# ScalarE instead of VectorE adds the epsilons to the layer-norm variances in the first FFN

## The chip, the cores and the metric

The kernel runs on one core of a Trainium2 chip. The metric is the device time of one execution in microseconds (us). The engines named here are TensorE (PE), VectorE (DVE), ScalarE (ACT), GpSimd (POOL) and SyncE (SP), which only issues transfers. Each engine works through its own instructions strictly in order, and semaphores tie the engines together.

## The reference

The input x has 4 x 2048 rows of 512 values. Three residual blocks follow one another; `spectral` is one and the same function in the first and third block.

```
def layernorm(v, eps=1e-5):  (v - mean) / sqrt(var + eps)

x = x + 0.5 * (real(ifft(fft(layernorm(x)) @ w)) + bias)      # first FFN
u = layernorm(layernorm(x)) * w1 + b1                          # the second norm belongs to the middle block
x_mid = layernorm(x) + S4D(u)      # causal convolution in time, per channel
x = x + x_mid + gelu(layernorm(x_mid)*w2+b2 @ fc1.T + b) @ fc2.T + b
x = x + 0.5 * (real(ifft(fft(layernorm(x)) @ w)) + bias)      # last FFN
```

The spectral product is one real matrix of 512 x 512, which the kernel builds at its start. Two norms in a row need two numbers from one variance v: 1/sqrt(v + eps) and, since the first norm divides the variance by (v + eps), a power of (1 + eps) v + eps * eps.

## The kernel before

The rows make 64 tiles of 128 rows, in 16 groups of four tiles. The kernel has a preparation (to about 100 us), the first FFN (about 100 to 384 us), a convolution stage, and a long last stage with the middle FFN and the last FFN. The change touches the first FFN alone.

There each engine runs its own list of work slot by slot; one slot is one tile, and four slots (j = 0 to 3) make a step g, one group. An engine does in slot (g, j) pieces of work that belong to different tiles, named by their distance d from tile 4g + j. For one slot they are, in the order in which the engine does them:

- TensorE: transposes of the next tile's z (L1750, four), then the product of this tile (L1758, twelve matmuls, and L1765 for the bias).
- ScalarE: L913 takes the next tile's transposed z out of PSUM (first half of a float16 split); L919 normalizes z two tiles ahead; L889 (`pair_up`) writes u of tile d = -8 into the big store; L932 (`u_high`) takes the first half of u of tile d = -7; in slot j = 1 L936 copies the four rstd values; L943 (`u_norm`) normalizes u of tile d = -5.
- VectorE: L1346 adds the product to x (tile d = -1); L1318 makes the second half of z; L1354 takes the statistics of the new x; and `u_low_part` (L1325) makes the second half of u of tile d = -7, after ScalarE's `u_high`. In slot j = 0 it also aggregates the statistics of group g - 1 of the new x (`x1_aggr`) and, after two more statistics (L1189), those of group g + 1 of the input (`x_aggr`), both at L1176, and adds the epsilons: L1302 and L1303 for the first, L1182 for the second, at the slot's end. In slot j = 1 it forms the shifts (L1310, L1312, L1200).
- GpSimd: L687 and L691 multiply and add the weights of u (tile d = -6); in slot j = 0 also the powers -1/2: L703 for x1 (waits for `x1_var`) and L643 for x (waits for `x_var`).

SyncE stores a finished group of x and loads the input three groups ahead. The load overwrites a buffer that ScalarE has read to the end, so it waits for u of the whole group before:

```
def load(g, quad, q):
    sp.wait_ge(u_norm, 4 * g)
    sp.sem_inc(gate, 1)
    sp.wait_ge(x1_stored[(q - 1) % 4], 16 * ((quad if q else quad - 1) + 1))
    sp.dma_start(xbuf[(q - 1) % 4], rows(x, g + 3)).then_inc(x_loaded[(q - 1) % 4], 16)
```

These are L449 to L452. The `u_norm` that load(g) waits for is the L943 of slot (g + 1, 0). Behind load(12), the last one, SyncE issues four transfers (L438) that copy the convolution's taps sixteen times in DRAM. After the last three stores it waits for these copies and loads taps from them (L482); TensorE's convolution (L1809) starts with those.

Of the kernel before, what the change touches and what calls it, by code (L numbers as in the profile page):

```python
# [22 lines left out]
ALU = mybir.AluOpType  # L23
ACT = mybir.ActivationFunctionType
# [14 lines left out]
GT = 4  # L39
# [17 lines left out]
EPS = 1e-5  # L57
# [9 lines left out]
def build(nc, x, wr, wi, ffn_bias, fc1t, fc2t, fc1b, fc2b, n1w, n1b, n2w, n2b, dskip, mixt, log_tau, log_dt,  # L67
# [9 lines left out]
    with ExitStack() as ctx:  # L77
# [23 lines left out]
        mv = sb("mv", [P, 2, GT, 2], F32)  # L101
        bn = sb("bn", [P, 2, GT, 6], F32)
        va = sb("va", [P, 14, GT], F32)
# [159 lines left out]
        x_bn, x_aggr, x_var, x_rstd, x_coef = [sem(n) for n in ("x_bn", "x_aggr", "x_var", "x_rstd", "x_coef")]  # L263
# [63 lines left out]
        def is_first(g):  # L327
            return isinstance(g, int) and g == 0
# [43 lines left out]
        def at_least(eng, semaphore, value):  # L372

            if not (isinstance(value, int) and value <= 0):
                eng.wait_ge(semaphore, value)
# [430 lines left out]
        def _(act):  # L806
# [75 lines left out]
            def pair_up(t):  # L882
                if isinstance(t.n, int) and t.n == 0:
                    for n in range(3):
# [5 lines left out]
                               pairs[t.j % 2].bitcast(F32).rearrange("p (b c o) -> p b c o", b=BLOCKS, o=1),  # L890
                               ACT.Copy).then_inc(u_paired, 1)

            def slot(g, quad, q, j):
                early = (g, j) if isinstance(g, int) else None
                if early == (-1, 3):
                    w1_mixed_high(0, 1, S3)
                if early == (0, 0):
                    w1_mixed_high(0, 2, N2)
                    w1_mixed_high(0, 3, S4)
                    w1_scale(1, range(2))  # L900
                if early == (0, 1):
                    w1_scale(1, range(2, 4))
                if early == (0, 3):
                    w1_mixed_high(1, 0, S1)
                    w1_mixed_high(1, 1, S3)
                if early == (1, 0):
                    w1_mixed_high(1, 2, N2)
                    w1_mixed_high(1, 3, S4)
                t = Tile(g, quad, q, j, 1)
                if t.real:  # L910
                    act.wait_ge(zt_psum, t.n + 1)
                    at_least(act, ffn_psum, t.n - 1)
                    act.activation(zt[:, t.j % 2, 0, :, :].rearrange("p k t -> p (k t)"), bank(t.j % 2), ACT.Copy)\  # L913
                       .then_inc(zt_high, 1)
                t = Tile(g, quad, q, j, 2)
                if t.real:
                    act.wait_ge(x_coef, t.g + 1)
                    at_least(act, zt_psum, t.n - 3)
                    act.activation(ring[:, t.j, :], xbuf[t.q][:, t.j, :], ACT.Identity,  # L919
                                   scale=va[:, X_RSTD[t.q % 2], t.j:t.j + 1],  # L920
                                   bias=va[:, X_SHIFT[t.q % 2], t.j:t.j + 1]).then_inc(z_ready, 1)
                t = Tile(g, quad, q, j, -8)
                if t.real:
                    pair_up(t)
                t = Tile(g, quad, q, j, -7)
                if t.real:
                    if in_drain(t.n):
                        act.wait_ge(u_drained, t.n - DRAIN + 1)
                    else:
                        act.wait_ge(u_done, t.n + 1)  # L930
                    at_least(act, u_paired, t.n - 1)
                    act.activation(high_half(t.j), uring[:, t.j, :], ACT.Copy).then_inc(u_high, 1)  # L932
                t = Tile(g, quad, q, j, -5)
                if t.real and t.j == 0:
                    act.wait_ge(x1_rstd, t.g + 1)
                    act.activation(alpha1[:, bass.ds(4 * t.g, GT)], va[:, U_RSTDS[t.q % 2], :], ACT.Copy)\  # L936
                       .then_inc(alpha_kept, 1)
                if t.real:
                    act.wait_ge(u_coef, t.g + 1)
                    at_least(act, u_low, t.n - 3)  # L940
                    if isinstance(t.n, int) and t.n == 0:
                        act.wait_ge(block_stored[0], 16)
                    act.activation(uring[:, t.j, :], xbuf[t.q][:, t.j, :], ACT.Identity,  # L943
                                   scale=va[:, U_RSTDS[t.q % 2] + 1, t.j:t.j + 1],
                                   bias=ubias[:, t.q % 2, t.j:t.j + 1]).then_inc(u_norm, 1)
                if isinstance(g, int) and (g, j) == (1, 0):
                    act.wait_ge(prep_pe, E["bias3"])
                    act.activation(b1n_row.rearrange("o (b n) -> o b n", b=4), psum[0:1, 4:8, :], ACT.Copy)\
                       .then_inc(prep_a, 1)
            each_tile(act, slot)  # L950


# [121 lines left out]
        def _(dve):  # L1074
# [104 lines left out]
            def variance(chain, aggr_done, var_done, var_out, g):  # L1179

                dve.wait_ge(aggr_done, g + 1)
                dve.tensor_scalar(var_out, mv[:, chain, :, 1], EPS, None, ALU.add).then_inc(var_done, 1)  # L1182
# [7 lines left out]
                if GT - 1 in some:  # L1190
                    ins.then_inc(x_bn, 1)

            def x_variance(g):
                at_least(dve, x_rstd, g)
                variance(0, x_aggr, x_var, va[:, 0, :], g)

            def x_shift(g, q):

                dve.wait_ge(x_rstd, g + 1)
# [47 lines left out]

            x_stats(Tile(0, 0, 0, 0, 0), range(GT))
            aggregate(0, x_bn, x_aggr, 0)
            x_variance(0)  # L1250

            def m_whole(i):

# [40 lines left out]
            done(dve.scalar_tensor_tensor(out=m_flat[:, 1, :], in0=m_src, scalar=scale(S_M), in1=m_flat[:, 0, :],  # L1294
                                          op0=ALU.mult, op1=ALU.subtract), "mlow")


            def x1_variances(g):

                dve.wait_ge(x1_aggr, g + 1)  # L1300
                at_least(dve, x1_rstd, g)
                dve.tensor_scalar(va[:, U_VARS, :], mv[:, 1, :, 1], EPS, None, ALU.add)  # L1302
                dve.tensor_scalar(va[:, U_VARS + 1, :], mv[:, 1, :, 1], 1.0 + EPS, EPS * EPS, ALU.mult, ALU.add)\  # L1303
                   .then_inc(x1_var, 1)

            def u_coefs(g, q):
                dve.wait_ge(x1_rstd, g + 1)
# [33 lines left out]
            def slot(g, quad, q, j):  # L1341
# [18 lines left out]
                if j == 0:  # L1360
                    following = after.real and not is_first(after.g)
                    if before.real:
                        aggregate(1, x1_bn, x1_aggr, before.g)
                        x1_variances(before.g)
                    if following:
                        x_stats(after, [2, 3])
                        aggregate(0, x_bn, x_aggr, after.g)
                    drained(Tile(g, quad, q, j, -6))
                    u_low_part(split)
                    if following:  # L1370
                        x_variance(after.g)
                elif j == 1:
                    if before.real:
                        u_coefs(before.g, before.q)
                    if after.real and not is_first(after.g):
                        x_shift(after.g, after.q)
                    drained(Tile(g, quad, q, j, -6))
                    u_low_part(split)
                else:
                    drained(Tile(g, quad, q, j, -6))  # L1380
                    u_low_part(split)
                    if j == 3 and later.real:
                        x_stats(later, [0, 1])
# [587 lines left out]
```

## Time and profile before

| | |
|---|---|
| three timed runs | 2060.41, 2063.37 and 2063.47 us, median 2063.37 us |
| the profiled execution | span 2059.4 us from its first to its last instruction; no time of its own is listed beside the span |
| busy over the span | PE 1892.3 us (92%), DVE 1379.5 (67%), ACT 918.5 (45%), POOL 966.9 (47%) |
| busy from 236 to 252 us (first FFN, 16 us) | DVE 14.43, PE 13.12, POOL 12.54, ACT 12.37 us |

The span begins with the first instruction and ends with the last; a timed run also holds what lies around it. The busy shares of the whole span are an average over four stages with different limits, and in the first FFN they differ from those of the rest.

### The profile page before, as it was taken

How to read it: one execution, taken by the hardware profiler on the slowest of the kernel's cores; microseconds unless marked ns; L12 is line 12 of the kernel's file. 1: busy time of each engine (PE TensorE's matmuls, PEld its weight loads, DVE VectorE, ACT ScalarE, POOL GpSimd, SP SyncE). 2: the span in 40 equal slices, each digit the busy share in tenths (PEclk: the TensorE clock that was granted, in tenths of full speed). 3: DMA queues.
4: the chain of work that ended last, by engine and by line, in shares of the span. 5: the costliest groups of instructions: out<-in, count | busy, mean ns of one | idle time of the engine just before them, and what ended most of it. 6: DMA issues, size and time to landing. Idle time of an engine off the chain costs nothing.

```text
span 2059.4 us, 34609 instructions
## 1 busy us (share of the span) xinstructions
PE 1892.3 (92%) x12416; PEld 1188.8 (58%) x12416; DVE 1379.5 (67%) x2392; ACT 918.5 (45%) x1525; POOL 966.9 (47%) x674
## 2 busy tenths in 40 slices
PE   7888878199847999999999999999999999999999
PEld 6443334077636566575756657576665756656574
DVE  4789999468884666656576665666656566665663
ACT  3577778355644234242533424244332424433250
POOL 0688778254434254343535434254443525444351
PEclk9999999599988999999999999999999999999999
DMA  7153333359993323233231322323133222313321
GB/s 256 62 185 123 122 123 154 145 147 307 260 340 77 62 57 78 56 76 86 63 66 53 78 67 73 77 62 68 51 78 78 81 59 62 72 54 70 77 42 42
DMA packets 282957, 210.63 MB, mean 102 GB/s; under 512 B 193059, under 2 KB 227491, under 8 KB 280996
## 3 DMA queue, kind: packets, MB, share of 16 engines
q1 hardware_dynamic: 282788, 208.35, 37.0%
q8 instruction: 111, 1.82, 0.4%
q14 instruction: 58, 0.47, 0.1%
HBM read 103.97 MB, written 66.56 MB: 83 GB/s over the span
## 4 chain that ended last, share of the span: by engine, by line
PE 77%; DVE 9%; issue 4%; SPq 3%; DMA 3%; ACT 2%; POOL 2%; another core or an unknown queue 0%; DVEq 0%; ACTq 0%; POOLq 0%
PE psum L1895 32%; PE psum L1851 29%; PE psum L1758 9%; PE psum L1809 3%; SPq L445 2%; DVE bn L1189 2%; PE psum L1721 1%; PE psum L1800 1%; DVE arena L1346 1%; PE psum L1818 1%; DVE ring L1396 1%; DVE va L1182 1%; DMA taps<-taps_copies 1%; POOL arena L663 1%; DVE taps L1318 1%
## 5 line engine op out<-in xcount | busy, mean ns | idle before, releaser
L1895 PE MATMUL psum<-arena 128*128 128x512 f16 x3072 | 668.3, 379 | 0.0
L1851 PE MATMUL psum<-arena 128*128 128x256 f16 x5376 | 598.1, 273 | 40.2 <-DMA arena<-taps 33.6
L1851 PEld LDWEIGHTS psum<-arena 128*128 128x128 f16 x5376 | 525.1, 98 | 116.5 <-issue 42.4
L1895 PEld LDWEIGHTS psum<-arena 128*128 128x128 f16 x3072 | 300.6, 98 | 355.6
L1758 PE MATMUL psum<-m_parts,taps 128*128 128x512 f16 x1536 | 358.6, 390 | 46.4 <-DVE taps L1318 43.3
L778 POOL TENSOR_SCALAR arena<-ring,sc 128x512 f16<-128x512 f32 x192 | 297.9, 1563 | 152.8 <-ACT ring L1032 147.7
L1758 PEld LDWEIGHTS psum<-m_parts,taps 128*128 128x128 f16 x1536 | 151.0, 100 | 227.2 <-issue 67.3
L643 POOL TENSOR_TENSOR va<-va,mhalf 128x4 f32<-128x4 f32 x47 | 48.2, 1025 | 470.8 <-DVE va L1182 470.3
L1046 ACT ACTIVATE ring<-psum 128x256 f32<-128x256 f32 x96 | 36.8, 383 | 355.1 <-PE psum L1851 344.7
L1616 DVE SCALAR_TENSOR_TENSOR arena<-ring,sc,arena 128x512 f16<-128x512 f32 x192 | 177.7, 925 | 11.8 <-POOL arena L778 11.8
L778 POOL TENSOR_SCALAR arena<-spare,sc 128x512 f16<-128x512 f32 x64 | 99.2, 1562 | 182.5 <-ACT spare L1032 180.5
L1032 ACT ACTIVATE ring<-ring,b1p,sc 128x256 f32<-128x256 f32 x192 | 135.1, 704 | 52.9 <-DVE ring L1611 43.6
L746 POOL TENSOR_TENSOR ring<-ring,spare 128x512 f32<-128x512 f32 x64 | 88.9, 1390 | 117.7 <-DVE ring L1396 117.7
L1000 ACT ACTIVATE arena<-arena,va 128x512 f32<-128x512 f32 x64 | 50.3, 810 | 201.7 <-DVE arena L1504 201.7
L1567 DVE SCALAR_TENSOR_TENSOR arena<-psum,sc,arena 128x512 f32<-128x512 f32 x64 | 47.7, 745 | 134.1 <-PE psum L1895 134.0
L1809 PEld LDWEIGHTS psum<-arena,taps 128*128 128x128 f16 x1536 | 106.2, 169 | 46.0 <-issue 25.4
L1809 PE MATMUL psum<-arena,taps 128*128 128x64 f16 x1536 | 105.1, 227 | 29.6 <-DMA taps<-taps_copies 29.6
L1560 DVE SCALAR_TENSOR_TENSOR arena<-psum,sc,arena 128x512 f32<-128x512 f32 x64 | 48.1, 751 | 115.1 <-PE psum L1758 115.0
L965 ACT ACTIVATE arena<-psum,sc 128x512 f32 (+1 forms) x64 | 77.7, 1215 | 70.2 <-PE psum L1818 70.2
L762 POOL TENSOR_TENSOR arena<-arena,b1s 128x512 f32<-128x512 f32 x64 | 100.9, 1606 | 15.4 <-DVE arena L1504 15.4
L1611 DVE TENSOR_TENSOR ring<-psum,ring 128x256 f32<-128x256 f32 x96 | 40.7, 424 | 77.8 <-PE psum L1851 77.7
L1396 DVE TENSOR_TENSOR_SCAN ring<-spare,psum 128x512 f32<-128x512 f32 x64 | 77.6, 1214 | 20.3 <-PE psum L1800 19.9
(192 smaller groups left out, 2457.0 us busy)
## 6 DMA issues: line engine op xcount, KB each, us to landing
arena<-in_x SPq DMA_DIRECT2D x16, 1024.0 KB, 7.3
x_scratch<-arena SPq DMA_DIRECT2D x16, 1024.0 KB, 5.3
taps<-taps_copies SPq DMA_DIRECT2D x64, 256.0 KB, 4.2
y_scratch<-arena SPq DMA_DIRECT2D x32, 512.0 KB, 6.1
arena<-y_scratch SPq DMA_DIRECT2D x15, 1024.0 KB, 6.0
arena<-x_scratch SPq DMA_DIRECT2D x15, 1024.0 KB, 5.5
out<-arena SPq DMA_DIRECT2D x15, 1024.0 KB, 4.4
taps<-taps_copies SPq DMA_DIRECT2D x64, 128.0 KB, 4.9
```

The lines of the kernel that those rows point to most:

```text
L746: pool.tensor_tensor(ring[:, i, :].rearrange("p (c t) -> p c t", c=OC), ring[:, i, :].rearrange("p (c t) -> p c t", c=OC), mix_s[:, bass.d ...
L762: pool.tensor_tensor(rbuf[par][:, j, :], rbuf[par][:, j, :], fc2_bias, ALU.add)\
L778: pool.tensor_scalar(hid[:, 0, p if lower else HP + p, :], h32[p % 3][:, 0 if lower else 1, :], scale(S_H), None, ALU.mult).then_inc(h_hig ...
L965: act.activation(stage[:, bass.ds((o - blk * (BLK // OC)) * OC, OC), :], bank(4 + i).rearrange("p (c t) -> p c t", c=OC), ACT.Copy, scale= ...
L1000: act.activation(ybuf[:, j, :], ybuf[:, j, :], ACT.Identity, scale=va[:, 1, j:j + 1], bias=va[:, 2, j:j + 1]).then_inc(z2_ready, 1)
L1032: act.activation(h32[p % 3][:, 0 if lower else 1, at], src, ACT.Gelu, scale=scale(C_W1), bias=b1p[:, p:p + 1] if lower else b1p[:, HP + p: ...
L1396: dve.tensor_tensor_scan(ring[:, i, :], carry[:, :], bank(i), 0.0, ALU.mult, ALU.add)\
L1616: dve.scalar_tensor_tensor(out=hid[:, 1, hc, :], in0=h32[p % 3][:, 0 if lower else 1, :], scalar=scale(S_H), in1=hid[:, 0, hc, :], op0=ALU ...
L1758: last = pe.matmul(dst, act_parts[:, a, k, :], m_parts[:, b, k, :], start=(n == 0), stop=(n == 3 * KC - 1 and not bias))
L1809: pe.matmul(bank(4 + i)[:, c * TILES:(c + 1) * TILES], taps[:, i, :, a, c], u_part(o, b, c, TILES), start=(c == 0 and n == 0), stop=False, ...
L1851: last = pe.matmul(chain(p), w1_sb[i][:, a, k, p * P:(p + 1) * P], gt[:, 4 * i + 2 * b + k, :], start=start and n == 0, stop=stop and n == ...
L1895: last = pe.matmul(bank(4 + j % 2), hid[:, a, hc, j * P:(j + 1) * P], w2_sb[:, b, hc, :], start=(p == 0 and not lower and n == 0), stop=(p ...
```

## The change

The three small additions leave VectorE. ScalarE does them, as Copy with an immediate scale and bias, in slot j = 0, between L919 (normalization of z) and `pair_up`. It waits for the first aggregate, writes both variances of x1 and signals `x1_var`; then it waits for the second aggregate, writes the variance of x and signals `x_var`. The very first group, ahead of the slots, keeps its addition on VectorE. All other work stays in its order.

```diff
+            def variances(before, after):
+                if before.real:
+                    act.wait_ge(x1_aggr, before.g + 1)
+                    at_least(act, x1_rstd, before.g)
+                    act.activation(va[:, U_VARS, :], mv[:, 1, :, 1], ACT.Copy, bias=EPS)
+                    act.activation(va[:, U_VARS + 1, :], mv[:, 1, :, 1], ACT.Copy, scale=1.0 + EPS, bias=EPS * EPS)\
+                       .then_inc(x1_var, 1)
+                if after.real and not is_first(after.g):
+                    act.wait_ge(x_aggr, after.g + 1)
+                    at_least(act, x_rstd, after.g)
+                    act.activation(va[:, 0, :], mv[:, 0, :, 1], ACT.Copy, bias=EPS).then_inc(x_var, 1)
...
                                    bias=va[:, X_SHIFT[t.q % 2], t.j:t.j + 1]).then_inc(z_ready, 1)
+                if j == 0:
+                    variances(Tile(g, quad, q, j, -GT), Tile(g, quad, q, j, GT))
                 t = Tile(g, quad, q, j, -8)
                 if t.real:
                     pair_up(t)
...
                     if before.real:
                         aggregate(1, x1_bn, x1_aggr, before.g)
-                        x1_variances(before.g)
                     if following:
                         x_stats(after, [2, 3])
                         aggregate(0, x_bn, x_aggr, after.g)
                     drained(Tile(g, quad, q, j, -6))
                     u_low_part(split)
-                    if following:
-                        x_variance(after.g)
```

On ScalarE, in slot (3, 0) and the beginning of (3, 1), the rows before were these (with the semaphores each waits for):

```order
L913 ACTIVATE taps<-psum 128x512 [waits ffn_psum,zt_psum]
L919 ACTIVATE ring<-arena,va 128x512 [waits zt_psum,x_coef]
L889 ACTIVATE arena<-spare 128x512 [waits u_low]
L932 ACTIVATE taps<-taps 128x512 [waits u_paired,u_done]
L943 ACTIVATE taps<-arena,ubias,va 128x512 [waits u_low,u_coef]
L913 ACTIVATE taps<-psum 128x512 [waits ffn_psum,zt_psum]
```

The same place in the changed kernel, where the old L913, L919, L932 and L943 are lines 926, 932, 947 and 958:

```order
L926 ACTIVATE taps<-psum 128x512 [waits ffn_psum,zt_psum]
L932 ACTIVATE ring<-arena,va 128x512 [waits zt_psum,x_coef]
L898 ACTIVATE va<-mv 128x4 [waits x1_rstd,x1_aggr]
L899 ACTIVATE va<-mv 128x4
L904 ACTIVATE va<-mv 128x4 [waits x_rstd,x_aggr]
L889 ACTIVATE arena<-spare 128x512 [waits u_low]
L947 ACTIVATE taps<-taps 128x512 [waits u_paired,u_done]
L958 ACTIVATE taps<-arena,ubias,va 128x512 [waits u_low,u_coef]
L926 ACTIVATE taps<-psum 128x512 [waits ffn_psum,zt_psum]
```

Three small instructions with waits for VectorE's two aggregates now stand ahead of L889, `u_high` and `u_norm` of that slot. On VectorE, in slot (3, 0) from the addition of the product on, the rows before were:

```order
L1346 SCALAR_TENSOR_TENSOR arena<-psum,sc,arena 128x512 [waits ffn_psum]
L1318 TENSOR_TENSOR taps<-psum,taps 128x512 [waits zt_high]
L1354 BN_STATS bn<-arena 128x6 [waits x1_ready]
L1176 BN_AGGR mv<-bn 128x2 [waits x1_bn]
L1176 BN_AGGR mv<-bn 128x2 x3
L1302 TENSOR_SCALAR va<-mv 128x4 [waits x1_rstd,x1_aggr]
L1303 TENSOR_SCALAR va<-mv 128x4
L1189 BN_STATS bn<-arena 128x6 x2
L1176 BN_AGGR mv<-bn 128x2 [waits x_bn]
L1325 TENSOR_TENSOR taps<-taps 128x512 [waits u_high]
L1182 TENSOR_SCALAR va<-mv 128x4 [waits x_aggr,x_rstd]
```

And in the changed kernel, where L1346, L1318, L1354, L1176, L1189 and L1325 are lines 1349, 1321, 1357, 1191, 1204 and 1328:

```order
L1349 SCALAR_TENSOR_TENSOR arena<-psum,sc,arena 128x512 [waits ffn_psum]
L1321 TENSOR_TENSOR taps<-psum,taps 128x512 [waits zt_high]
L1357 BN_STATS bn<-arena 128x6 [waits x1_ready]
L1191 BN_AGGR mv<-bn 128x2 [waits x1_bn]
L1191 BN_AGGR mv<-bn 128x2 x3
L1204 BN_STATS bn<-arena 128x6 x2
L1191 BN_AGGR mv<-bn 128x2 [waits x_bn]
L1328 TENSOR_TENSOR taps<-taps 128x512 [waits u_high]
```

The three additions are gone from VectorE; the last row, which waits for ScalarE's `u_high` of this slot, now follows the aggregate that ScalarE waits for ahead of that `u_high`.

## Rows read from the trace of the kernel before

**Rows 1.** TensorE's timeline: start, us, engine, line, operation, shapes, count [idle before <-releaser]
```profile
215.22 4.03 PE L1758 MATMUL psum<-m_parts,taps 128*128 128x512 f16 x12 [2.72 <-DVE taps L1318]
...
219.48 0.83 PE L1750 MATMUL psum<-ident,ring 128*128 128x128 f32 x4
...
411.91 1.68 PE L1809 MATMUL psum<-arena,taps 128*128 128x64 f16 x24 [23.60 <-DMA taps<-taps_copies]
```

**Rows 2.** Waits of SyncE's queue, whole span: us in total, times, longest
```profile
SPq L450 <- ACT taps L943: 9.4, 12, 1.8
...
SPq L482 <- DMA taps_copies<-taps_scratch: 4.0, 1, 4.0
```

**Rows 3.** SyncE's timeline, one load, then the last load and the copies
```profile
209.85 0.39 SPq L452 DMA_DIRECT2D arena<-in_x  x1
...
316.92 0.38 SPq L452 DMA_DIRECT2D arena<-in_x  x1
317.35 3.19 SPq L438 DMA_DIRECT2D taps_copies<-taps_scratch  x4
...
401.44 6.17 SPq L482 DMA_DIRECT2D taps<-taps_copies  x8
```

**Rows 4.** Busy us (x instructions) by engine in a stretch, granted clock, DMA share, GB/s
```profile
364.00:380.00 16.00, 0.00 (x0) 0.00 (x0) 10.65 (x24) 12.85 (x18) 8.12 (x6) 0.58 0.25 110
```

**Rows 5.** VectorE's timeline, L1182 in step 2 and in step 13
```profile
123.46 1.23 DVE L1182 TENSOR_SCALAR va<-mv 128x4 f32<-128x4 f32 x1
...
319.92 1.23 DVE L1182 TENSOR_SCALAR va<-mv 128x4 f32<-128x4 f32 x1
```

**Rows 6.** VectorE's timeline, step 7 and the beginning of step 8
```profile
211.75 0.38 DVE L1176 BATCH_NORM_AGGREGATE mv<-bn 128x2 f32<-128x6 f32 x4 [0.16 <-DVE bn L1189]
212.05 0.70 DVE L1325 TENSOR_TENSOR taps<-taps 128x512 f16<-128x512 f32 x1
212.64 1.23 DVE L1182 TENSOR_SCALAR va<-mv 128x4 f32<-128x4 f32 x1
213.78 0.74 DVE L1346 SCALAR_TENSOR_TENSOR arena<-psum,sc,arena 128x512 f32<-128x512 f32 x1
...
215.64 0.67 DVE L1310 SCALAR_TENSOR_TENSOR ubias<-mv,va 128x4 f32<-128x4 f32 x1
...
223.38 1.07 DVE L1325 TENSOR_TENSOR spare<-taps,spare 128x512 f16<-128x512 f32 x1 [0.16 <-ACT spare L932]
...
229.62 0.38 DVE L1176 BATCH_NORM_AGGREGATE mv<-bn 128x2 f32<-128x6 f32 x4 [0.16 <-DVE bn L1189]
```

**Rows 7.** ScalarE's timeline, step 7
```profile
206.50 0.82 ACT L919 ACTIVATE ring<-arena,va 128x512 f32<-128x512 f32 x1
207.21 1.12 ACT L889 ACTIVATE arena<-spare 128x512 f32 x1
...
208.74 0.83 ACT L943 ACTIVATE taps<-arena,ubias,va 128x512 f32<-128x512 f32 x1
209.43 0.61 ACT L913 ACTIVATE taps<-psum 128x512 f16<-128x512 f32 x1
...
212.88 1.07 ACT L889 ACTIVATE arena<-taps 128x512 f32 x1 [2.13 <-DVE taps L1325]
...
214.52 0.18 ACT L936 ACTIVATE alpha<-va 128x4 f32 x1
216.34 0.81 ACT L943 ACTIVATE taps<-arena,ubias,va 128x512 f32<-128x512 f32 x1 [1.65 <-DVE ubias L1310]
...
220.48 0.58 ACT L913 ACTIVATE taps<-psum 128x512 f16<-128x512 f32 x1
...
223.89 0.59 ACT L913 ACTIVATE taps<-psum 128x512 f16<-128x512 f32 x1
```

**Rows 8.** GpSimd's timeline, step 7
```profile
212.10 1.74 POOL L691 TENSOR_TENSOR taps<-taps,b1s 128x512 f32<-128x512 f32 x1
```

**Rows 9.** The page's DMA issues: count, KB each, median us from issue to landing
```profile
arena<-in_x SPq DMA_DIRECT2D x16, 1024.0 KB, 7.3
```

More of the change, by code:

```diff
@@ L1191, in x_stats @@
                     ins.then_inc(x_bn, 1)
-            def x_variance(g):
-                at_least(dve, x_rstd, g)
-                variance(0, x_aggr, x_var, va[:, 0, :], g)
             def x_shift(g, q):
@@ L1249, in _ @@
             aggregate(0, x_bn, x_aggr, 0)
-            x_variance(0)
+            variance(0, x_aggr, x_var, va[:, 0, :], 0)
             def m_whole(i):
@@ L1295, in _ @@
                                           op0=ALU.mult, op1=ALU.subtract), "mlow")
[L1298 to L1304, printed above, removed]
             def u_coefs(g, q):
```

## The prediction

> **What bounds the kernel now.** I read the page first: TensorE is busy over nearly the whole span, but the change lies in the first FFN, so I went to the place where that stage hands over to the next and followed it back. The reader should see four things.
>
> First, in TensorE's timeline the convolution starts at 411.91, after TensorE has idled 23.60 us for taps from DRAM [rows 1]. Everything later hangs on that start. So the end of the first FFN itself is covered: the stage could end some 20 us later without moving it.
>
> Second, SyncE loads those taps at 401.44, when the four copies that it issued at 317.35 are done; it waited 4.0 us for exactly that [rows 2, 3]. So the time that counts is the moment at which the copies are issued. They stand behind load(12), issued at 316.92 in step 13, and each load waits for ScalarE's L943: 12 waits, 9.4 us together [rows 2]. In step 7 the load went out at 209.85, 0.28 us after L943 of the first slot ended at 208.74 + 0.83 = 209.57 [rows 3, 7].
>
> Third, the steps are even: L1182 stands at 123.46 in step 2 and at 319.92 in step 13, so eleven steps took 196.46 us, 17.86 us each [rows 5].
>
> Fourth, one step in detail. I call X the end of the second aggregation in slot j = 0: 211.75 + 0.38 = 212.13 in step 7, and 229.62 + 0.38 = 230.00 in step 8 [rows 6]. At X, ScalarE is ahead: it did L919 of slot 0 at 206.50, went on to L889 at 207.21 and L943 at 208.74, began slot 1 at 209.43, and only there waited, 2.13 us for VectorE's L1325 and then 1.65 us for L1310 [rows 7]. VectorE has no such pause in this part.
>
> **What the change takes away.** L1302 and L1303 are gone, two instructions of four columns ahead of X. The nearest row is L936 of that shape on ScalarE, 0.18 us, part of it beside its neighbour [rows 7]; I put the two at 0.15 us together (bounds 0 and 0.36), by which X itself comes sooner. L1182 is the bigger piece: from its start at 212.64 to L1346 at 213.78 it holds VectorE for 1.14 us [rows 6], for four values per partition. It ends at 213.87, and GpSimd's L691 ends at 212.10 + 1.74 = 213.84 [rows 8]. The Trainium skill, page "SBUF — State Buffer", section "SBUF: two separate sides", says that VectorE and GpSimd share a pair of ports under an exclusive lock, so that the later of the two stands still until the other is through; the trace agrees, 213.87 against 213.84. By that rule the lock could simply pass to the next VectorE instruction with two inputs in SBUF and the gain be nil; by the rows it would be 1.14 us.
>
> **What it adds.** ScalarE now stops after L919 of slot 0, at 207.2 in step 7, until X at about 212. What is queued behind those waits: L889, L932, L943 of this slot, then all of the next slots. Who waits for that: VectorE's L1325 of the same slot (it needs L932), GpSimd's weights, and SyncE's load (it needs L943). So from X on the step becomes one ring, which I add up.
>
> ScalarE part. From X to L889: a wake-up and one instruction of four columns; L936 of that shape lasts 0.18 [rows 7], and I take 0.2 (bounds 0.1 and 0.4). The two other small ones run while ScalarE waits anyway and cost nothing; without that cover they would be 0.2 to 0.4. L889 to the next L913: 209.43 - 207.21 = 2.22. Slot 1: 223.89 - 220.48 = 3.41, and 0.1 for L936, whose 0.18 overlaps its neighbour. Slot 2: 3.41. In slot 3 from L913 at 220.48 to VectorE's L1325 at 223.38, which waited for ScalarE's L932: 2.90 [rows 6, 7]. Sum 0.2 + 2.22 + 3.51 + 3.41 + 2.90 = 12.24 us.
>
> VectorE part. From that L1325 to the next X: 230.00 - 223.38 = 6.62 [rows 6]. In it L1325 took 1.07, where the one at 212.05 took 0.70: it, too, met a GpSimd instruction. In the ring GpSimd gets its u 5 us later relative to X and, per slot, does its two operations between two L1325, so I take the 0.37 off (bounds 0 and 0.37), and the 0.15 of L1302 and L1303. 6.10 us remain.
>
> The ring is 12.24 + 6.10 = 18.34 us against 17.86 now: **0.48 us more per step**. Two things checked against it. L1310 sits at X + 0.2 + 1.7 (L889 to L1325, 2.90 less 3.41 - 2.22) + 0.6 + 1.86 (213.78 to 215.64) = X + 4.4, or up to 0.8 later behind L691, and ScalarE wants it at X + 0.2 + 2.22 + 3.41 + 0.1 - 0.7 = X + 5.2: no wait, or a tenth. TensorE's product of the third slot took 4.03 us after 2.72 idle, and the transposes behind it end at 219.48 + 0.83 - 215.22 = 5.09 after its start [rows 1]; it would start near X + 4.3 and be ready near X + 9.4, where ScalarE's L913 stands at X + 9.3: 0 to 0.2 us. The 1.14 us of L1182 drop out: they lay on VectorE between X and a point where VectorE now waits for ScalarE.
>
> The load. Now it goes out at 209.85 - 212.13 = X - 2.28. After the change L943 of slot 0 starts 208.74 - 207.21 = 1.53 after L889, lasts 0.83, and the load follows 0.28 later: X + 0.2 + 1.53 + 0.83 + 0.28 = X + 2.84. That is **5.12 us later, once**, since only load(12) carries the copies. For the other loads it costs nothing: they land after about 7.3 us [rows 9], at X + 10.1, and VectorE first reads that input behind the L1325 at X + 12.2. That cover is 2 us; without it each step would pay the excess.
>
> The sum to the issue of the copies: eleven steps from step 2 to step 13, 11 x 0.48 = 5.3, less 0.15, plus 5.1: 10.3 us. Steps 0 and 1 I take as nothing: VectorE waits there for GpSimd's power, which is late from preparation work. The copies take as long as before (401.44 - 317.35 = 84.1 us), nothing ahead of 411.91 can absorb it, and the convolution starts 10.3 us later. The span becomes 2059.4 + 10.3 = 2069.7 us. The profiled execution has no time of its own beside its span; the span lies 4.0 us under the median of the three runs, and I add the shift to that median: 2063.4 + 10.3 = **2073.7 us**.
>
> Its own range: with the wake-up at 0.1 the ring is 18.24, and the shift 4.2 + 5.0 = 9.2, so 2072.6. With the wake-up at 0.4, L1325 still delayed by 0.37 and TensorE by 0.2, the ring is 19.11, the shift 13.8 + 5.0 = 18.8, so 2082.2.
>
> **The rivals.**
>
> Faster: VectorE, busy 90% of this stage, loses 1.14 + 0.15 = 1.29 us per step, and ScalarE's stop falls into time in which it waits anyway. Then eleven steps give 14.2 us, and if the load kept its place the time is 2049.2. The Trainium skill, page "Perfetto Trace Analysis", section "Optimizing Scalar/DVE Operations", points this way: with VectorE saturated, moving work to ScalarE may make sense. For it: ScalarE's 2.13 + 1.65 = 3.78 us of idle in each step. Against: it stops from 207.2 to X + 0.2, about 5 us. It decides from the point at which that stop is shorter than 3.78 us; it is not. Chance 5%.
>
> Covered: the copies end when they did before although they start later. For it: after 364 us the DMA engines are only 25% busy at 110 GB/s [rows 4], so the copies are not held by full engines, and started later they would run beside fewer loads and stores. Against: load(12) is the last load either way, and the same three stores run beside them. It needs copies that are 10 us of 84 shorter. The time is then 2063. Chance 6%.
>
> Ring only: load(12) is not what holds the copies, and only the longer steps count: 2063.4 + 5.2 = 2068.6. Against: SyncE issues in order, and 12 loads out of 12 waited for L943. Chance 6%.
>
> **How the numbers follow.** Forecast 83%, ring only 6%, covered 6%, faster 5%. About 0.2%, 4.1 us, is what a measurement of this kernel can tell from no change. Slower 89%, same 6%, faster 5%. The range runs from the ring-only case to just under the forecast's upper bound: 2068 to 2081.
>
> **What the profile after would show.** Per step: ScalarE's new L904 behind about 3 us of waiting for the first aggregate and 1.5 for the second; L889 in slot 1 and L943 in slot 1 without their 2.13 and 1.65; VectorE's L1325 in slot 0 waiting about 2 us for ScalarE; steps of 18.3 to 18.5 us. SyncE's last load near 327 instead of 316.92, right behind L943; the taps near 412; L1809 near 422, still after an idle stretch that ends with the taps. Later stages as long as before. The forecast is wrong if the steps are not longer than 17.86, if the load goes out ahead of X, or if the copies take clearly less than 84 us.

## The result and the profile after

The change costs time: 2080.90 us, median of four runs (2078.38 to 2082.32), against 2063.42 us of the kernel before (four runs, 2060.41 to 2065.05) beside it; ratio 1.0087, 95% interval 1.0073 to 1.0102. That is 17.5 us more by the medians where 10.3 were forecast, at the upper end of the range. The profiled execution has a span of 2079.5 us, 20.1 us more than that of before.

The rows that answer to those shown of before, beginning with SyncE's waits (us in total, times, longest) [rows 2]:

```profile
SPq L450 <- ACT taps L958: 65.4, 12, 5.6
...
SPq L482 <- DMA taps_copies<-taps_scratch: 3.6, 1, 3.6
```

SyncE's timeline, one load, then the last load, the copies and the taps [rows 3]:

```profile
202.40 0.39 SPq L452 DMA_DIRECT2D arena<-in_x  x1
...
332.03 0.38 SPq L452 DMA_DIRECT2D arena<-in_x  x1
332.47 2.57 SPq L438 DMA_DIRECT2D taps_copies<-taps_scratch  x4
...
414.75 5.79 SPq L482 DMA_DIRECT2D taps<-taps_copies  x7
```

L958 is the old L943, the normalization of u. The wait of each load for it grew from 9.4/12 = 0.8 to 5.5 us, and the last load went out 15.1 us later than before; the copies still follow it by 0.4 us.

VectorE's timeline, X (the end of the second aggregate) in steps 2 and 13 in place of L1182, which is gone from here, and behind them one slot 0, with X at 218.80 [rows 5, 6]:

```profile
124.42 0.38 DVE L1191 BATCH_NORM_AGGREGATE mv<-bn 128x2 f32<-128x6 f32 x4
...
218.42 0.38 DVE L1191 BATCH_NORM_AGGREGATE mv<-bn 128x2 f32<-128x6 f32 x4 [0.15 <-DVE bn L1204]
220.61 0.74 DVE L1328 TENSOR_TENSOR taps<-taps 128x512 f16<-128x512 f32 x1 [1.82 <-ACT taps L947]
221.24 0.74 DVE L1349 SCALAR_TENSOR_TENSOR arena<-psum,sc,arena 128x512 f32<-128x512 f32 x1
...
231.04 0.76 DVE L1328 TENSOR_TENSOR spare<-taps,spare 128x512 f16<-128x512 f32 x1 [0.85 <-ACT spare L947]
...
329.13 0.38 DVE L1191 BATCH_NORM_AGGREGATE mv<-bn 128x2 f32<-128x6 f32 x4 [0.15 <-DVE bn L1204]
```

X moves from 124.80 to 329.51 us in eleven steps: 18.61 us each. The 1.14 us of L1182 are gone, and VectorE waits 1.82 us for ScalarE in the same place.

ScalarE's timeline, the slot before and the same slot 0 [rows 7]:

```profile
209.90 0.60 ACT L926 ACTIVATE taps<-psum 128x512 f16<-128x512 f32 x1 [0.86 <-PE psum L1750]
...
217.13 0.20 ACT L898 ACTIVATE va<-mv 128x4 f32<-128x4 f32 x1 [2.52 <-DVE mv L1191]
217.24 0.19 ACT L899 ACTIVATE va<-mv 128x4 f32<-128x4 f32 x1
218.83 0.21 ACT L904 ACTIVATE va<-mv 128x4 f32<-128x4 f32 x1 [1.40 <-DVE mv L1191]
218.94 1.07 ACT L889 ACTIVATE arena<-spare 128x512 f32 x1
...
224.02 0.81 ACT L958 ACTIVATE taps<-arena,ubias,va 128x512 f32<-128x512 f32 x1
```

This is the stop that was forecast: two waits, then L889 0.14 us behind X, and no idle any more ahead of L958 in slot 1. The first row was not forecast: here ScalarE waits 0.86 us for TensorE.

TensorE's timeline, the product in question in two steps and the start of the convolution [rows 1]:

```profile
203.29 1.11 PE L1750 MATMUL psum<-ident,ring 128*128 128x128 f32 x4 [3.76 <-ACT ring L932]
204.20 4.93 PE L1758 MATMUL psum<-m_parts,taps 128*128 128x512 f16 x12
209.19 0.60 PE L1750 MATMUL psum<-ident,ring 128*128 128x128 f32 x4
...
222.48 1.12 PE L1750 MATMUL psum<-ident,ring 128*128 128x128 f32 x4 [3.62 <-ACT ring L932]
223.38 3.88 PE L1758 MATMUL psum<-m_parts,taps 128*128 128x512 f16 x12
...
425.04 1.69 PE L1809 MATMUL psum<-arena,taps 128*128 128x64 f16 x24 [22.52 <-DMA taps<-taps_copies]
```

The convolution starts 13.1 us later than before. Of [rows 4, 8, 9] little is new: from 364 to 380 us the DMA engines are 28% busy, GpSimd's L691 beside X ends at 220.39 where no VectorE instruction meets it, and the input lands 5.2 us behind its load in place of 7.3.

The rest of the 20.1 us lies where nothing was expected, in the last stage. I count it from TensorE's first output product (L1895) to the end. That product before and then after:

```profile
667.13 2.75 PE L1895 MATMUL psum<-arena 128*128 128x512 f16 x12
```

```profile
680.42 2.75 PE L1895 MATMUL psum<-arena 128*128 128x512 f16 x12
```

To the ends of the spans, 2059.4 and 2079.5, this is 1392.3 and 1399.1 us. A step of the stage (one store of output to the next) lasts 88.5 us on either side, except at five turns of its loop, where it lasts 89.7 to 90.5 us before and 90.1 to 92.6 us after. There TensorE is idle and the profile shows nothing that it waited for, which the waits of the stage call "issue" (us in total, times, longest). Before:

```profile
PE psum L1851 <- issue: 5.7, 5, 1.8
```

After:

```profile
PE psum L1851 <- issue: 9.5, 5, 2.4
```

One such turn in TensorE's timeline, before and then after:

```profile
1333.36 25.82 PE L1851 MATMUL psum<-arena 128*128 128x256 f16 x234 [0.96 <-issue]
```

```profile
1349.03 27.23 PE L1851 MATMUL psum<-arena 128*128 128x256 f16 x234 [2.43 <-issue]
```

The gap is longer, and the product behind it, the same 234 matmuls, lasts 1.41 us longer. The gaps are longer by 3.8 us in all; two of the five products behind them, this one and one of 27.54 us, make up most of the rest.

### The profile page after: what moved, and what is told of

It is laid out like the page before. It is cut to its first block, busy times and chain, and to the rows that moved or that the text cites. A ratio compares the mean times of both kernels' runs of the same rounds, so it can differ in the third digit from the quotient of the medians.

```text
span 2079.5 us, 34584 instructions
## 1 busy us (share of the span) xinstructions
PE 1901.0 (91%) x12395; PEld 1194.6 (57%) x12416; DVE 1350.7 (65%) x2345; ACT 922.5 (44%) x1572; POOL 950.5 (46%) x674
## 3 DMA queue, kind: packets, MB, share of 16 engines
q8 instruction: 111, 1.82, 0.4%
## 4 chain that ended last, share of the span: by engine, by line
PE 76%; DVE 8%; ACT 4%; issue 4%; DMA 3%; SPq 3%; POOL 1%; another core or an unknown queue 0%; ACTq 0%; DVEq 0%; POOLq 0%
PE psum L1895 32%; PE psum L1851 28%; PE psum L1758 9%; PE psum L1809 2%; SPq L445 2%; DVE bn L1204 2%; PE psum L1721 1%; PE psum L1800 1%; DMA taps<-taps_copies 1%; ACT ring L932 1%; ACT arena L889 1%; DVE ring L1396 1%; POOL arena L663 1%; PE psum L1818 1%; DVE arena L1349 1%
## 5 line engine op out<-in xcount | busy, mean ns | idle before, releaser
L1895 PE MATMUL psum<-arena 128*128 128x512 f16 x3072 | 668.3, 379 | 0.0
L1895 PEld LDWEIGHTS psum<-arena 128*128 128x128 f16 x3072 | 300.5, 98 | 355.7
L778 POOL TENSOR_SCALAR arena<-ring,sc 128x512 f16<-128x512 f32 x192 | 302.9, 1589 | 160.7 <-ACT ring L1047 156.8
L1758 PE MATMUL psum<-m_parts,taps 128*128 128x512 f16 x1536 | 362.6, 393 | 7.1 <-DVE taps L1321 6.4
L1758 PEld LDWEIGHTS psum<-m_parts,taps 128*128 128x128 f16 x1536 | 154.4, 101 | 186.3 <-issue 27.6
L1750 PE MATMUL psum<-ident,ring 128*128 128x128 f32 x256 | 43.6, 297 | 52.3 <-ACT ring L932 50.0
```

Source lines behind the costliest of these rows:

```text
L778: pool.tensor_scalar(hid[:, 0, p if lower else HP + p, :], h32[p % 3][:, 0 if lower else 1, :], scale(S_H), None, ALU.mult).then_inc(h_hig ...
L1758: last = pe.matmul(dst, act_parts[:, a, k, :], m_parts[:, b, k, :], start=(n == 0), stop=(n == 3 * KC - 1 and not bias))
L1895: last = pe.matmul(bank(4 + j % 2), hid[:, a, hc, j * P:(j + 1) * P], w2_sb[:, b, hc, :], start=(p == 0 and not lower and n == 0), stop=(p ...
```

## The experiments

Twelve kernels ran, each beside the kernel before. X is the end of the second aggregate, "steps" the eleven from step 2 to step 13, "copies last" the time from their issue to that of the taps' load, "last stage" as above. From the profiles (us):

| kernel | X, step 2 | X, step 13 | per step | copies issued | copies last | convolution | last stage |
|---|---|---|---|---|---|---|---|
| before | 122.95 | 319.41 | 17.86 | 317.35 | 84.1 | 411.91 | 1392.3 |
| before_again | 126.32 | 322.83 | 17.86 | 320.77 | 84.4 | 415.40 | 1391.9 |
| after | 124.80 | 329.51 | 18.61 | 332.47 | 82.3 | 425.04 | 1399.1 |
| after_again | 122.55 | 325.79 | 18.48 | 328.75 | 82.3 | 421.44 | 1397.3 |
| late_copies | 124.35 | 320.76 | 17.86 | 325.78 | 80.6 | 416.77 | 1391.9 |
| x1_only | 126.21 | 323.61 | 17.95 | 324.99 | 83.0 | 417.80 | 1394.7 |
| pe_fill | 126.31 | 328.54 | 18.38 | 331.52 | 82.1 | 424.00 | 1392.6 |
| slot1 | 126.52 | 316.53 | 17.27 | 314.18 | 84.7 | 409.25 | 1396.4 |

**late_copies**: the kernel before, with the copies held until ScalarE has normalized one more tile of u than the last load waits for.

```
 load(GROUPS - 4, QUADS - 1, 0)
+sp.wait_ge(u_norm, 4 * (GROUPS - 4) + 1)
+sp.sem_inc(gate, 1)
 for i in range(4):
     copy_taps(i)
```

> The kernel before with one wait more: SyncE holds the four copies of the taps until ScalarE has normalized the first u of the next group, 7.4 us later than before (216.34 + 0.81 against the load at 209.85, in step 7's times). Nothing else changes. If the issue of the copies is what the convolution waits for: steps unchanged at 17.86 us, TensorE's L1809 some 7.4 us later, time 7.4 us longer (+0.36%). If the copies end when they did before (the rival that the shift is covered): no change.

Measured: 2064.89 us, ratio 1.0011 (1.0000 to 1.0021). The copies go out 7.5 us behind the last load in place of 0.4, last 80.6 us in place of 84.1, and the convolution starts 4.9 us later, 1.3 of which the stage was late anyway. So in this profile half of a shift of the copies reaches the convolution, and the other half is absorbed; the prediction had it that "nothing ahead of 411.91 can absorb it". The time grew by 2.15 us, not by 7.4.

**x1_only**: the changed kernel, with x's epsilon (L904) back on VectorE.

```
-    if after.real and not is_first(after.g):
-        act.wait_ge(x_aggr, after.g + 1)
-        at_least(act, x_rstd, after.g)
-        act.activation(va[:, 0, :], mv[:, 0, :, 1], ACT.Copy, bias=EPS).then_inc(x_var, 1)
...
     u_low_part(split)
+    if following:
+        at_least(dve, x_rstd, after.g)
+        variance(0, x_aggr, x_var, va[:, 0, :], after.g)
```

> One part of the change alone: ScalarE writes the two variances of x1, VectorE keeps the addition L1182 for x at the end of slot 0. ScalarE then stops only until the first aggregate, about 3.3 us, less than the 3.78 us that it idles in each step before. By the ring: steps stay at 17.9 us (0.1 either way), the load goes out about 3.3 us later once, time 3 to 4 us over the kernel before. If instead the three small instructions on ScalarE themselves were dear: steps longer by two thirds of what the whole change costs, some 0.5 us each, and 8 us or more in time.

Measured: 2068.36 us, ratio 1.0023 (1.0015 to 1.0032), 5.6 us over the kernel before and not 3 to 4; the last stage, 2.4 us longer, accounts for the excess. ScalarE stops only for the first aggregate, 1.7 us ahead of X. The step grows by 0.09 us, the copies go out at X + 1.4 in place of X + 3.0 (after) and X - 2.1 (before). The second wait is what makes the step longer; the first one already costs most of the load.

**pe_fill**: the changed kernel, with 14 matmuls into a bank that nobody reads, in slot 2, so that TensorE does not idle ahead of the next product.

```
+if j == 2 and not (isinstance(g, int) and not 2 <= g < GROUPS):
+    for _ in range(14):
+        pe.matmul(bank(7), m_parts[:, 0, 0, 0:P], m_parts[:, 0, 0, :], start=True, stop=True)
```

> The whole change, and TensorE runs 14 more matmuls that nothing reads at the start of each third slot, in the 3.6 us in which it idles there. If the steps of 19.2 to 19.6 us come from TensorE's slow product after that idle (3.88 us for twelve against 2.75, then ScalarE 0.86 us idle for the transposes): all products take 2.75 us, all steps 18.2 to 18.4 us, and the time is some 3 to 4 us under the changed kernel. If those long steps come from something else (the lock between VectorE and GpSimd, the small instructions): the steps stay uneven, and the time is that of the changed kernel.

Measured: 2071.52 us, ratio 1.0035 (1.0022 to 1.0048), 9.4 us under the changed kernel (6.6 under its repeat, below) and not 3 to 4. In the profile none of the 48 products L1758 of steps 2 to 13 lasts over 2.75 us; in the changed kernel nine last 3.7 to 5.2 us. The rows give the length of the stretch, busy us (x instructions) of TensorE, its weight loads, VectorE, ScalarE and GpSimd, then the granted clock of TensorE, DMA share and GB/s; the changed kernel from the idle stretch through the slow product to the next:

```profile
199.50:203.20 3.70, 0.03 (x1) 0.00 (x0) 1.88 (x5) 3.56 (x7) 3.70 (x4) 0.81 0.08 28
204.20:209.10 4.90, 4.90 (x13) 1.84 (x13) 3.94 (x8) 4.84 (x9) 3.13 (x3) 0.55 0.54 196
209.60:212.40 2.80, 2.80 (x15) 1.32 (x14) 1.83 (x3) 2.50 (x4) 2.06 (x2) 1.00 0.00 0
```

And pe_fill at the same product:

```profile
204.40:207.20 2.80, 2.77 (x14) 1.18 (x13) 2.80 (x7) 2.80 (x6) 1.85 (x2) 1.00 0.85 311
```

Behind 3.76 us of idle TensorE runs the product at a granted clock of 0.55, near the lower of its two levels, 1.2 GHz; kept busy, it runs it at 1.00, 2.4 GHz. The steps come to 18.38 us on average: the ring, forecast at 18.34. So the slow product is worth 2.5 us of the eleven steps (1.0 against the repeat). Another 6.5 us (4.7 against the repeat) came from the last stage, in which these matmuls do not occur.

**slot1**: the changed kernel, with ScalarE's three instructions one slot later.

```
-if j == 0:
-    variances(Tile(g, quad, q, j, -GT), Tile(g, quad, q, j, GT))
+if j == 1:
+    variances(Tile(g, quad, q, 0, -GT), Tile(g, quad, q, 0, GT))
```

> The same three additions on ScalarE, but one slot later: between the normalization of z and the pairing of u in slot 1, where ScalarE before the change waits 2.13 us anyway and where both aggregates are there within 1.5 us. By the ring: ScalarE's stop costs nothing, L943 of slot 0 and with it the load keep their place, and VectorE's 1.14 + 0.15 us per step become a gain: steps of 16.6 to 16.9 us, copies 11 to 14 us sooner, time 11 to 14 us under the kernel before. If the cost of the change came from the instructions or from lost lock order and not from where ScalarE stands: slower than before here too.

Measured: 2059.41 us, ratio 0.9982 (0.9972 to 0.9992), the right sign and under a third of the size. ScalarE's longer waits from 120 to 340 us (us in total, times, longest), first the changed kernel:

```profile
ACT va L898 <- DVE mv L1191: 30.1, 12, 2.9
ACT va L904 <- DVE mv L1191: 16.6, 12, 1.4
ACT taps L926 <- PE psum L1750: 3.0, 4, 0.9
```

And slot1:

```profile
ACT va L904 <- DVE mv L1191: 16.8, 12, 1.4
ACT arena L889 <- DVE taps L1328: 6.1, 13, 0.5
```

The wait for the first aggregate is all but gone and no product of TensorE is slow; the steps are 17.09 us in the rule, 17.27 on average, 0.59 less than before. Three things took the rest. The last stage is 1396.4. The steps from X of step 1 to that of step 3 took 16.98 and 18.65 us, where they took 15.26 and 17.79 before. And VectorE still stands behind GpSimd, as two of its rows in slot1 show, with GpSimd's operation beside the first, which ends at 217.81 where VectorE's ends at 217.83:

```profile
216.60 1.23 DVE L1211 SCALAR_TENSOR_TENSOR va<-mv,va 128x4 f32<-128x4 f32 x1
...
223.85 1.86 DVE L1328 TENSOR_TENSOR spare<-taps,spare 128x512 f16<-128x512 f32 x1 [0.60 <-ACT spare L947]
```

```profile
216.54 1.27 POOL L687 TENSOR_TENSOR taps<-taps,spare 128x512 f32<-128x512 f32 x1
```

L1211 is 0.15 us long alone. The Trainium skill, page "SBUF — State Buffer", section "SBUF: two separate sides", has the two engines exclude one another at a shared pair of ports; by that rule, with one VectorE instruction out of GpSimd's way, the wait can fall on another one that reads twice from SBUF, and these rows agree, 217.83 against 217.81.

**before_again** and **after_again**: both kernels as they are, once more.

> The kernel before once more, with nothing changed, for what one profile differs from the next of the same program. Theory program (what the last stage loses at the turns of its loop belongs to the program as it is laid out): the time from TensorE's first output product of that stage to the end is 1388 again, within 1 us, and the five turns lose 6.8 us again. Theory chance (those losses differ from run to run): the last stage comes out elsewhere by several us. Either way the eleven steps of the first FFN take 196.5 us, the copies 84.1 us, and the time is 2063, ratio 1.000; the preparation ahead of step 1 may come out up to 2 us longer than in the first profile, whose span was the shortest of all.

> The changed kernel once more, with nothing changed. Theory program: the last stage takes 1395 again, within 1 us, two of its five turns losing 4 us each, and the steps of the first FFN 18.6 us, with three or four long ones again; the time is 2080 to 2081, ratio 1.0085. Theory chance: the last stage comes back to 1388, and the time of this run to 2074 or so.

Measured: 2063.05 us, ratio 1.0005 (0.9995 to 1.0014), and 2078.10 us, ratio 1.0084 (1.0067 to 1.0100). The expectations count the last stage from TensorE's second group of output products, 3.9 us later than the table does. The last stage repeats within 0.4 us for the kernel before and 1.8 for the changed one, TensorE's idle of its turns being 4.3 (5.7) and 9.1 us (9.5). So most of it belongs to the program, not to chance, though for the changed kernel not within the 1 us that was expected: one of its turns lost 4 us in the repeat, two in the first profile. What does vary is the preparation: X of step 2 came at 122.95 and 126.32 with one program, at 124.80 and 122.55 with the other, so most of the 1.85 us between the first two profiles says nothing of the change. Only step 1, from its X to that of step 2, repeats: 15.26 and 15.24 us before, 15.81 and 15.68 after.

**after_dvepad**: the changed kernel, with 36 tiny memsets of VectorE behind the first FFN, where VectorE waits for the convolution.

```
+for n in range(36):
+    dve.memset(pad[:, n:n + 1], 0.0)
```

> The changed kernel with 36 tiny memsets of VectorE behind the first FFN, some 2 to 3 us of VectorE's time where it then waits for the convolution, so nothing of the work on the path is changed. Theory program (layout): the turns of the last stage lose another sum than 13.6 us, more or less by several us, while the first FFN, the copies and the convolution are those of the changed kernel; the time moves by as much from 2080.9. Theory work (the last stage is longer because it meets the later work of the first FFN, or because of what ScalarE does now): the turns lose 13.6 us again, and the time is 2081 within 1 us.

Measured: 2091.45 us, ratio 1.0142 (1.0126 to 1.0159). The steps are those of the changed kernel, 18.68 us; the last stage takes 1406.6 us. At each of its five turns TensorE is now held a second time, by VectorE:

```profile
PE psum L1854 <- issue: 9.6, 5, 2.1
PE psum L1854 <- DVE ring L1607: 8.2, 5, 2.3
```

And VectorE for its part waits there for nothing that the profile shows; its own waits of after_dvepad:

```profile
DVE va L1556 <- issue: 19.7, 5, 4.0
DVE ring L1600 <- issue: 8.6, 4, 2.2
```

In the changed kernel the first of these was 14.6 and the second did not occur. Thirty-six instructions, done hundreds of microseconds earlier, cost 7.5 us at turns that they have no part in (9.3 against the repeat). What differs there is the place of the later instructions in VectorE's program.

**before_actpad**: the kernel before, with 35 tiny instructions of ScalarE in the same place.

```
+for n in range(35):
+    act.activation(pad[:, n:n + 1], mhalf[:, 0:1], ACT.Copy)
```

> The kernel before with 35 tiny instructions of ScalarE behind the first FFN, 6 us of ScalarE's time in a stretch in which TensorE idles 23 us for the taps. Theory program (layout): steps of 17.86 us, copies and the convolution's start as in the kernel before, but the turns of the last stage's loop lose another sum than the 5.2 to 5.7 us that TensorE's own idle is there, as the changed kernel with VectorE's 36 memsets did; the time differs from 2063 by up to 10 us. Theory work: the last stage takes 1392 from TensorE's first output product to the end, as in both profiles of the kernel before, and the time is 2063.

Measured: 2062.88 us, ratio 0.9998 (0.9989 to 1.0007); last stage 1391.4, TensorE's idle at the turns 3.8 us. A miss for the theory in its plain form: not every shift of a program costs. A delay of ScalarE may be covered at these turns, which no run tests, so this does not refute the theory either.

**slot1_spread**: slot1, with the copies in 12 pieces behind the loads, pairs of 1020 KB in steps 1 to 3 and 12, single ones in between.

```
 for g in range(1, 4):
     store(g, 0, g)
     load(g, 0, g)
+    copy_taps(2 * g - 2, 2)
...
         load(4 * quad + q, quad, q)
+        copy_taps(4 * quad + q + 2)
...
-for i in range(4):
-    copy_taps(i)
+copy_taps(COPIES - 2, 2)
```

Here `copy_taps(i, n)` copies n pieces from piece i on (one without n), and the wait ahead of the taps' load counts all transfers; so it is in the next three kernels.

> The changed kernel with ScalarE's epsilons in slot 1 in place of slot 0, and the copies of the taps issued in 12 pieces, one or two behind each load from step 1 on, in place of four at the end. Theory late copies (the convolution's start is set by the copies' issue behind the last load, and only for that): the copies are done by the end of the first FFN or some us behind it, TensorE's wait of 20 us for the taps is mostly gone, the convolution starts near 388 to 392 in place of 409.25, and the time is 2059.4 - 18 = about 2041, ratio 0.989. Rival (the pieces are in the way of the loads, stores and reads of the first FFN, which then takes longer): the steps grow beyond 17.3 us, by up to 1 us each, and half or more of the gain is lost: 2050 or more.

Measured: 2054.07 us, ratio 0.9958 (0.9944 to 0.9971). TensorE's wait for the taps is gone, and two steps of 25 us take the gain back, as in VectorE's first:

```profile
181.49 1.28 DVE L1205 BATCH_NORM_STATS2 bn<-arena 128x6 f32<-128x512 f32 x2 [7.83 <-DMA arena<-in_x]
```

So both theories were right in part. That the pairs hold the loads is what the next three bear out: with single pieces no step is that long.

**before_thin**, **after_thin**, **slot1_thin**: the kernels before, changed and slot1, all with the same edit, 16 pieces of the copies: one behind each of the first eleven loads, three behind the last, and one behind each of two stores.

```
 for g in range(1, 4):
     store(g, 0, g)
     load(g, 0, g)
+    copy_taps(g - 1)
...
         load(4 * quad + q, quad, q)
+        copy_taps(4 * quad + q - 1)
...
-for i in range(4):
+for i in range(GROUPS - 5, COPIES - 2):
     copy_taps(i)
 for q in range(1, 4):
     store(GROUPS - 4 + q, QUADS - 1, q)
+    if q < 3:
+        copy_taps(COPIES - 3 + q)
```

> The kernel before with the copies of the taps in 16 pieces of 510 KB: one behind each of the first eleven loads, three behind the last, one behind each of two stores. Theory late copies: the copies are done before the first FFN ends, so the 23 us in which TensorE waits for the taps are gone, the convolution starts about 5 us behind its first product, near 389, and the time is 2063 - 23 = 2040, ratio 0.989. Rival (as with pairs of pieces, whose third and fourth steps took 25 us because a load had to stand behind them): the pieces hold loads, and one or more steps are longer by some us.

> The changed kernel with the same 16 pieces. With the copies out of the way the load's 5 us don't count any more, only the end of the first FFN. By the theory of the ring (0.4 us per ordinary step, 1 us in three or four of them that meet a slow product of TensorE, nothing absorbed by shorter copies) the convolution starts 8 to 10 us later than in the kernel before with the same pieces, and by the theory of the program's layout the last stage is 5 to 7 us longer: 2040 + 13 to 17 = 2053 to 2057. If the ring cost nothing without the load, it is 2040 to 2047.

> ScalarE's epsilons in slot 1 and the same 16 pieces. Steps of 17.1 to 17.3 us, no step of 25 us as with pairs, the convolution near 386 and the time 2059.4 - 23 = 2036, ratio 0.987, give or take the 4 us that the turns of the last stage differ by from program to program; with loads held by the pieces 2045 or more.

Measured: before_thin 2038.50 us, ratio 0.9880 (0.9865 to 0.9896); after_thin 2054.62, 0.9959 (0.9945 to 0.9973); slot1_thin 2036.87, 0.9871 (0.9856 to 0.9886). The last is the fastest, and both it and before_thin beat the two kernels of the case. The convolution now follows TensorE's first product there (L1804 here) without a wait, in before_thin:

```profile
386.15 4.20 PE L1804 MATMUL psum<-arena,to_state 128*128 128x512 f16 x12 [22.37 <-ACT arena L893]
390.19 1.66 PE L1813 MATMUL psum<-arena,taps 128*128 128x64 f16 x24
```

In after_thin:

```profile
399.42 4.50 PE L1804 MATMUL psum<-arena,to_state 128*128 128x512 f16 x12 [22.89 <-ACT arena L893]
403.75 1.63 PE L1813 MATMUL psum<-arena,taps 128*128 128x64 f16 x24
```

That the copies' issue set the start of the convolution is shown with this. The change still costs 16.1 us between the two: with the copies out of the way the end of the first FFN decides, which lies 13.3 us later, 2.1 of them before step 2 (1.6 ahead of X of step 1, where the preparation varies by itself), 6.7 in the eleven steps (18.47 us each) and 4.4 behind step 13. After_thin's last stage is 1393.5 us, TensorE's idle at the turns 6.3 us, with the same instructions of ScalarE, VectorE and TensorE as in the changed kernel; only SyncE's program differs. So what ScalarE does now does not by itself make the stage 1399 us long.

## Why the prediction was wrong

It was wrong by its size: slower was right, 10.3 us was not. By its own steps, from the two pairs of profiles in the table (before and after, then the repeats):

**The load: right.** The copies went out at X - 2.06 and go out at X + 2.96: 5.02 us in both pairs, forecast 5.1. The mechanism, ScalarE's L943 queued behind the wait for X, is the one in the rows.

**The ring: right, 0.1 us too long.** An ordinary step takes 18.23 to 18.42 us, most of them under 18.31, forecast 18.34. The lock's part held: in slot 3 L1328 takes 0.76 us (at 231.04) where L1325 took 1.07.

**TensorE's slow product: mis-sized.** It was bounded at 0 to 0.2 us per step from one row in which the product took 4.03 us [rows 1], the shortest of eight slow ones in that trace (4.03 to 4.44). With 3.4 to 3.8 us of idle ahead of it in place of 2.72, it takes up to 5.2, and each time that it takes 4.9 or more, ScalarE's L926 waits 0.7 to 1.0 us: three times in the first profile, 2.4 us in all, once in the second, 1.0. Besides, the steps after X of steps 4, 5 and 8 took 0.3 to 0.4 us more in the repeat and in pe_fill (18.55 to 18.65 us); in two of them ScalarE's L958 waited 0.2 us for VectorE's L1313, the new line of L1310, which the prediction had at none or a tenth. The steps grew by 8.25 and 6.73 us in all, forecast 5.3.

**The copies "as long as before": failed.** They last 82.3 us in place of 84.1 and 84.4. The rival "covered" had a part in it, 2 of 15 us here and half of the shift in late_copies.

These misses cancel, by luck. To the start of the convolution, without what lies ahead of X of step 2 (1.85, and -3.77 in the second pair), the change adds 11.3 and 9.8 us, where 10.3 were forecast. Step 1, which the prediction took as nothing, adds another 0.5.

**"Later stages as long as before": failed, and this is the miss that counts.** The last stage is 6.8 and 5.4 us longer, none of which was forecast. Together with step 1 the change then comes to 18.6 and 15.6 us, where the two medians moved by 17.5 and 16.9. It is lost at five turns of a loop whose instructions the change does not touch, as TensorE's idle without a wait and, at one or two of them, a slower product right behind it. Shown: it repeats with the same program (before_again, after_again); VectorE's 36 memsets add 7.5 us there; it shrinks to 1392.6 and 1393.5 when TensorE's or SyncE's program alone is altered (pe_fill, after_thin). The profiles fall into two groups: where VectorE still does all three additions, the stage takes 1391.4 to 1392.3 us in all five, with the copies late (1391.9) or in pieces (1391.7) or ScalarE's program longer; where ScalarE does two or three of them, it takes 1392.6 to 1406.6 us in all nine, and there SyncE's program alone moves it (slot1 1396.4, slot1_spread 1399.9, slot1_thin 1394.8). The change takes some instructions out of VectorE's program and puts some into ScalarE's; the place of instructions in the programs is an explanation that fits these, but it is argued and not shown. A shift in time of the engines against each other at the turns would fit as well, and no run separates the two; so the cause of this part stays open.

**The rivals.** "Ring only" fell with the load. "Faster" fell as worked out, on the position of the stop: the Trainium skill, page "Perfetto Trace Analysis", section "Optimizing Scalar/DVE Operations", proposes moving work to ScalarE where VectorE is saturated. Here that gives a ratio of 1.0087 in slot 0 and of 0.9982 in slot 1, where ScalarE arrives after the first aggregate.

## What to carry to other kernels

An offloaded instruction costs where its wait stands in the new engine's order, and what stands behind it there: three tiny instructions cost 17.5 us in one slot, 5 to 7 of them in the last stage, and gain 3.3 us in the next. A transfer that sets a later stage's start should not be queued behind a step's last load if it can go out in pieces earlier: with one piece of 510 KB per step that was worth 24 us here (22.5 in slot1), and 5 us where pairs held a load. And in a program of 34584 instructions a measured difference of 5 us may lie at the turns of a loop that the edit never touched: compare the stages one by one before a cause is named.

## What the runs showed of the hardware

At the turns of a long loop an engine can stand still with nothing to wait for that the profile shows: in the profiles here TensorE 0.3 to 2.4 us and VectorE 2.8 to 4.0 us a turn, by program. Instruction reads do occur in the trace, as queues of their own (packets, MB, share), here of the changed kernel:

```profile
q8 instruction: 111, 1.82, 0.4%
q14 instruction: 56, 0.46, 0.1%
```

By the first row a packet is 1.82 MB / 111 = 16.4 KB, by the second 0.46 MB / 56 = 8.2 KB. The Trainium skill, page "Advanced Engine Details and Errata", section "ISA Cache", speaks of lines of 16 KB, which are 256 instructions; the size agrees with the first row, not with the second. That a late read of such a line is what holds an engine at a turn is not shown by any run here.

TensorE's clock often fell behind an idle stretch, but not always: behind 3.76 us of idle the twelve matmuls took 4.93 us, at a granted clock of 0.55, and 2.75 us in every step in which 14 further matmuls filled the gap. Idle stretches of one length gave both: in the kernel before, 2.71 us of idle stood ahead of a product of 4.31 us and of one of 2.75 us, the second in the row here.

```profile
197.36 2.75 PE L1758 MATMUL psum<-m_parts,taps 128*128 128x512 f16 x12 [2.71 <-DVE taps L1318]
```
